# A new order of fc2, gathers, mask comparisons and flag, and a rectification shared by two engines

### What is the reference?

```python
# end of the Swin block
h = jax.nn.gelu(xn @ fc1_w + fc1_b, approximate=False)
h = h @ fc2_w + fc2_b
x = x + h                                                     # in NCHW
# mobile block: 24 -> 144 -> 24 channels
mask = (conv1x1(x, w_mask) + b_mask >= 0)
mask_dilate = maxpool3x3(mask)
s = sigmoid(mean(x, (2, 3)) @ w_sal.T + b_sal)
thr = top_k(s, 72)[0][:, -1:]
vector = (s >= thr)                                           # per image and channel
h = relu(bn(conv1x1(x, w_pw1))) * mask_dilate * vector
h = relu(bn(dwconv3x3(h, w_dw))) * mask * vector
h = bn(conv1x1(h, w_pw2)) * mask
out = x + h
```

### Which lines change?

The last fc2 step now goes ahead of the gathers `w1` and `near` of the first quad. Mask logits 0 and `saliency(1)` go ahead of the first `pw1`, with the mask in banks 2 and 3 in place of 4 and 5. On DVE mask comparison 0 goes ahead of `logits(1)`; comparisons 1 and 2 and the copy of the flag go between the taps of block 2 and those of block 3, which are no longer split. The overflow product on PE goes from the end of block 7 to ahead of mask logits 1. ACT rectifies block 4 ahead of copying the second rest gather. For blocks 5 to 8 ACT's `relu2` does the group `a` = 0 alone, and a new `relu2` on DVE does `a` = 1, with a semaphore `h2_dve` of its own that PE waits for beside `h2_act`.

```diff
@@ -64,6 +64,7 @@
 H1_BUFFER = {0: 0, 1: 1, 4: 2, 5: 3, 6: 0, 7: 1, 8: 2}
 REPLACES = {6: 0, 7: 1, 8: 4}
 RELU2_ORDER = (0, 1, 2, 4, 5, 3, 6, 7, 8)
+SHARED = (5, 6, 7, 8)
 CROWS = CR + 2
 BND, STACKED, TAP0, BN1 = P, P + 1, P + 1 + Q, P + 1 + Q + len(TAPS)
 MIX = BN1 + 1
@@ -215,8 +216,8 @@
             "pool_done pool_spread sal_mm sal_biased sal_tanh sal_step vec_ready place_mm")
         place_ready, select_ready, gather_mm, gathered, over_ready, over_mm, flag_ready = sems(
             "place_ready select_ready gather_mm gathered over_ready over_mm flag_ready")
-        diag_ready, pw1_mm, h1_act, edges_zero, taps_mm, h2_act, taps_dve = sems(
-            "diag_ready pw1_mm h1_act edges_zero taps_mm h2_act taps_dve")
+        diag_ready, pw1_mm, h1_act, edges_zero, taps_mm, h2_act, h2_dve, taps_dve = sems(
+            "diag_ready pw1_mm h1_act edges_zero taps_mm h2_act h2_dve taps_dve")
         mask_mm, mask_ready, last_mm, last_taken, out_ready, h3_copied = sems(
             "mask_mm mask_ready last_mm last_taken out_ready h3_copied")
 
@@ -259,7 +260,11 @@
             return len(PE_BLOCKS) * r + PE_BLOCKS.index(b)
 
         def h2_writes(r, b):
-            return 2 * (BLOCKS * r + RELU2_ORDER.index(b) + 1)
+            done = RELU2_ORDER[:RELU2_ORDER.index(b) + 1]
+            return (2 * BLOCKS - len(SHARED)) * r + sum(1 if d in SHARED else 2 for d in done)
+
+        def h2_shared(r, b):
+            return len(SHARED) * r + SHARED.index(b) + 1
 
         def dve_taps_up_to(r, b):
             return 4 * len(TAPS) * (len(DVE_BLOCKS) * r + DVE_BLOCKS.index(b) + 1)
@@ -579,11 +584,6 @@
             for s in range(STEPS):
                 for k in range(2 * s + RING, min(2 * s + RING + 2, 2 * STEPS)):
                     fc1(k)
-                if s == STEPS - 1:
-                    pe.wait_ge(place_ready, 2)
-                    gather_w1(0, 0, 7)
-                    pe.wait_ge(gelu_done, 2 * STEPS - 2)
-                    gather_near(0, 4)
                 fc2(s)
                 if s == NW:
                     saliency(0)
@@ -638,9 +638,13 @@
                     pe.wait_ge(borders_zero, 4)
                     pe.wait_ge(h1_act, h1_writes(r, rounds_up_to(b)))
                     if b != PE_BLOCKS[0]:
-                        pe.wait_ge(h2_act, h2_writes(r, PE_BLOCKS[PE_BLOCKS.index(b) - 1]))
+                        previous = PE_BLOCKS[PE_BLOCKS.index(b) - 1]
+                        pe.wait_ge(h2_act, h2_writes(r, previous))
+                        if previous in SHARED:
+                            pe.wait_ge(h2_dve, h2_shared(r, previous))
                     elif r:
-                        pe.wait_ge(h2_act, 2 * BLOCKS * r)
+                        pe.wait_ge(h2_act, h2_writes(r - 1, BLOCKS - 1))
+                        pe.wait_ge(h2_dve, h2_shared(r - 1, BLOCKS - 1))
                 for j in ((0, 1, 2, 3), (4, 5, 6, 7, 8))[part]:
                     dy, dx = TAPS[j]
                     for c in range(4):
@@ -681,6 +685,8 @@
 
             def h2_written(r, b):
                 pe.wait_ge(h2_act, h2_writes(r, b))
+                if b in SHARED:
+                    pe.wait_ge(h2_dve, h2_shared(r, b))
 
             def later_mask(r, quad, h, bank):
 
@@ -700,23 +706,28 @@
 
             def overflow():
                 pe.wait_ge(over_ready, 1)
-                nc.tensor.matmul(psum[0:1, 0, 0:1], L("ones"), overs, start=True, stop=True).then_inc(over_mm, 1)
+                nc.tensor.matmul(psum[0:1, 0, BANK - 1:BANK], L("ones"), overs, start=True, stop=True).then_inc(over_mm, 1)
 
             def evacuated(r, n, k):
                 pe.wait_ge(h1_act, h1_writes(r, round_number(n, k)))
 
             def convolve(r):
                 if r == 0:
+                    pe.wait_ge(place_ready, 2)
+                    gather_w1(0, 0, 7)
+                    gather_near(0, 4)
+                    pe.wait_ge(x2_whole, 2)
+                    mask_logits(0, 2)
+                    saliency(1)
                     pe.wait_ge(gathered, copied(0, "near", 0))
                     pw1(0, 0, 0)
+                    pe.wait_ge(mask_ready, 1)
                     pw1(0, 0, 1)
-                    saliency(1)
                     pe.wait_ge(sal_biased, 2)
                     gather_far(0, 4)
                     pw1(0, 0, 2)
                     pw1(0, 0, 3)
                     pe.wait_ge(gathered, copied(0, "far", 0))
-                    mask_logits(0, 4)
                     count_kept(1)
                 else:
                     pe.wait_ge(last_taken, 8 * r)
@@ -735,8 +746,8 @@
                 pw1(r, 1, 0)
                 pw1(r, 1, 1)
                 if r == 0:
-                    pe.wait_ge(mask_ready, 1)
                     pe.wait_ge(place_ready, 4)
+                    pe.wait_ge(gathered, copied(0, "far", 0))
                 taps(r, 0, 0)
                 pw1(r, 1, 2)
                 pw1(r, 1, 3)
@@ -756,12 +767,14 @@
                 pw1(r, 2, 3)
                 if r == 0:
                     evacuated(0, 2, 2)
+                    overflow()
                     mask_logits(1, 0)
                     evacuated(0, 2, 3)
                     mask_logits(2, 2)
                 taps(r, 4, 0)
                 if r == 0:
                     pe.wait_ge(mask_ready, 2)
+                    pe.wait_ge(flag_ready, 1)
                     gather_rest(0, 0)
                 taps(r, 4, 1)
                 if r == 0:
@@ -797,9 +810,6 @@
                     mask_logits(6, 0)
                     pe.wait_ge(mask_ready, 6)
                     mask_logits(7, 2)
-                    pe.wait_ge(mask_ready, 7)
-                    overflow()
-                    pe.wait_ge(flag_ready, 1)
                     pe.wait_ge(mask_ready, 8)
                 else:
                     evacuated(r, 4, 3)
@@ -1020,7 +1030,7 @@
                     act.wait_ge(taps_dve, dve_taps_up_to(r, b))
                 else:
                     act.wait_ge(taps_mm, taps_before(r, b) + 1)
-                for a in range(2):
+                for a in range(1 if b in SHARED else 2):
                     rows = h2[b][:, a::2, :]
                     nc.scalar.activation(rows, rows if b in DVE_BLOCKS else psum[:, 4 + 2 * a:6 + 2 * a, 0:CC], ACT.Relu,
                                          bias=far_col(b, a, BND)).then_inc(h2_act, 1)
@@ -1072,8 +1082,9 @@
                 relu2(r, 2)
                 if r == 0:
                     rest_gathered(0, 0, 0)
+                relu2(r, 4)
+                if r == 0:
                     rest_gathered(0, 1, 2)
-                relu2(r, 4)
                 relu1(r, 3, 0)
                 relu1(r, 3, 1)
                 relu1(r, 3, 2)
@@ -1293,6 +1304,10 @@
                         else:
                             dve.wait_ge(taps_dve, first + 4 * (j - 1) + quarter + 1)
                             nc.vector.scalar_tensor_tensor(sums, h1_rows, weight, sums, ALU.mult, ALU.add).then_inc(taps_dve, 1)
+
+            def relu2(r, b):
+                dve.wait_ge(taps_mm, taps_before(r, b) + 1)
+                nc.vector.tensor_scalar(h2[b][:, 1::2, :], psum[:, 6:8, 0:CC], far_col(b, 1, BND), 0.0, ALU.add, ALU.max).then_inc(h2_dve, 1)
 
             def mask_out(m, bank):
 
@@ -1330,11 +1345,11 @@
                 if r == 0:
                     pool(1)
                     dve.wait_ge(bn_step, 7)
+                    mask_out(0, 2)
                     logits(1)
                     sigmoid(1)
                     own_values(1)
                     choose(1)
-                    mask_out(0, 4)
                     places(1)
                     selections(1)
                     link(nc.vector.tensor_scalar(over, kept, float(CAP), None, ALU.is_gt))
@@ -1342,17 +1357,18 @@
                     dve.wait_ge(borders_zero, 4)
                     dve.wait_ge(gathered, copied(0, "far", 0))
                     taps(0, 2)
-                    taps(0, 3, range(0, 4))
                     mask_out(1, 0)
+                    dve.wait_ge(over_mm, 1)
+                    nc.vector.tensor_copy(flag[:, :], psum[0:1, 0, BANK - 1:BANK]).then_inc(flag_ready, 1)
                     mask_out(2, 2)
-                    taps(0, 3, range(4, len(TAPS)))
+                    taps(0, 3)
+                    relu2(r, 5)
                     mask_out(3, 0)
+                    relu2(r, 6)
                     mask_out(4, 0)
                     mask_out(5, 2)
                     mask_out(6, 0)
                     mask_out(7, 2)
-                    dve.wait_ge(over_mm, 1)
-                    nc.vector.tensor_copy(flag[:, :], psum[0:1, 0, 0:1]).then_inc(flag_ready, 1)
                 else:
                     dve.wait_ge(last_mm, 4 * r)
                     dve.wait_ge(out_stored, 16 * 2 * B * r)
@@ -1362,8 +1378,12 @@
                     dve.wait_ge(gathered, copied(r, "rest", 1))
                     taps(r, 2)
                     taps(r, 3)
+                    relu2(r, 5)
+                    relu2(r, 6)
```

(2 more changed lines are left out.)

### What does the profiler show before the change?

One profiled execution on the slowest core, in us unless ns is written; L12 is line 12 of the kernel. 1 busy time (PEld: TensorE's weight loads), 2 busy tenths in 40 slices (PEclk: granted clock), 3 DMA queues, 4 the chain that ended last, 5 costly groups with the idle time before them and its releaser, 6 DMA issues. The chain is left out here.

```text
span 461.2 us, 16046 instructions
## 1 busy us (share of the span) xinstructions
PE 414.9 (90%) x7134; PEld 253.0 (55%) x7134; DVE 259.8 (56%) x490; ACT 259.0 (56%) x462; POOL 117.8 (26%) x106
## 2 busy tenths in 40 slices
PE   5977999999999999999979989989999697989980
PEld 3434766766777666766645422255685264444540
DVE  0435777777777778877833323634349990003614
ACT  3985667677777777666659978914333403350110
POOL 3203543455454444443410000020008300000000
PEclk9998999999999999999999968965599958999996
DMA  8400000000000000000000000000000000000224
GB/s 340 172 0 1 4 4 1 3 3 1 4 4 3 3 3 2 3 4 3 1 3 1 0 1 0 2 1 1 0 4 4 2 4 1 3 3 3 62 50 108
DMA packets 1511, 9.37 MB, mean 20 GB/s; under 512 B 288, under 2 KB 288, under 8 KB 1184
## 3 DMA queue, kind: packets, MB, share of 16 engines
q1 hardware_dynamic: 1440, 8.32, 5.4%
HBM read 5.91 MB, written 2.41 MB: 18 GB/s over the span
## 5 line engine op out<-in xcount | busy, mean ns | idle before, releaser
L1411 POOL TENSOR_TENSOR arena<-arena 128x588 f32<-128x588 f32 x64 | 75.1, 1174 | 121.2 <-DVE arena L1140 121.1
L649 PE MATMUL psum<-xn_h,dwork 32*32 32x392 f32 x2016 | 65.9, 538 | 3.7 <-ACT arena L1025 2.6
L875 ACT ACTIVATE arena<-arena 128x588 f32<-128x588 f32 x64 | 44.5, 695 | 32.6 <-POOL arena L1411 32.6
L1138 DVE TENSOR_TENSOR arena<-psum,early 128x588 f32<-128x588 f32 x64 | 49.1, 768 | 20.6 <-PE psum L392 19.6
L882 ACT ACTIVATE arena<-psum 98x588 f32<-98x588 f32 x64 | 42.0, 656 | 28.6 <-PE psum L403 28.6
L403 PE MATMUL psum<-early,arena 128*98 128x128 f32 x384 | 55.0, 279 | 2.0 <-ACT arena L882 1.9
L649 PEld LDWEIGHTS psum<-xn_h,dwork 32*32 32x32 f32 x2016 | 39.5, 108 | 24.6 <-issue 14.2
L1140 DVE TENSOR_REDUCE arena<-arena 128x12 f32<-128x588 f32 x64 | 49.0, 766 | 2.2
L392 PE MATMUL psum<-arena 64*49 64x147 f32 x1024 | 46.6, 297 | 2.4 <-DVE arena L1138 2.4
L403 PEld LDWEIGHTS psum<-early,arena 128*98 128x98 f32 x384 | 39.2, 127 | 16.1 <-issue 13.1
L392 PEld LDWEIGHTS psum<-arena 64*49 64x49 f32 x1024 | 28.0, 121 | 22.7 <-issue 17.5
(11 more groups left out here) (133 smaller groups left out, 633.2 us busy)
## 6 DMA issues: line engine op xcount, KB each, us to landing
out<-x SPq DMA_DIRECT2D x16, 147.0 KB
late<-late_in SPq DMA_DIRECT2D x1, 1836.5 KB, 14.1
x<-x_in SPq DMA_DIRECT2D x2, 784.0 KB, 5.6
x<-x_in SPq DMA_DIRECT2D x1, 1568.0 KB, 10.2
early<-early_in SPq DMA_DIRECT2D x1, 538.0 KB, 5.5
early<-early_in SPq DMA_DIRECT2D x1, 256.5 KB, 2.8
```

Source lines behind the costliest of these rows:

```text
L649: mm = nc.tensor.matmul(psum[Q * c:Q * (c + 1), 4 + 2 * (quarter % 2) + quarter // 2, 0:CC], diag[number % 2][rows, Q * j:Q * (j + 1)], h1 ...
L875: nc.scalar.activation(score[p], score[p], ACT.Exp).then_inc(p_ready, 1)
L1138: nc.vector.tensor_tensor(score[p].rearrange("p (b n) -> p b n", b=2), psum[:, 0:2, 0:UC // 2], rel, ALU.add).then_inc(s_biased, 1)
L1411: nc.gpsimd.tensor_tensor(v, v, top, ALU.subtract).then_inc(s_shifted, 1)
```

### How fast was the old version?

| what | us |
|---|---|
| time, median of 3 runs (lowest, highest) | 464.81 (463.28, 466.39) |
| the profiled execution's own time | 463.01 |
| its span in the profile | 461.2 |
| PE busy | 414.9 (90%) |
| DVE busy | 259.8 (56%) |
| ACT busy | 259.0 (56%) |
| POOL busy | 117.8 (26%) |

### Faster or slower?

Faster: a run takes 3.9% less time than it did.

The new kernel takes 446.62 us (median of 4 runs, 445.69 to 447.39) against 464.73 us for the kernel before, measured in turn with it: 18.1 us less, a ratio of 0.961 with a 95% interval of 0.957 to 0.965. The profiled executions took 446.17 us (span 444.3) and 463.01 us (span 461.2). Beside the first four experiments the kernel before took 462.9 to 466.7 us in 21 of 25 runs and 456.7 to 459.8 us in four, at a higher mean granted clock (0.929 to 0.938 against 0.919 to 0.929), so the table of experiments gives medians of all runs beside ratios that rest on the fastest runs.

A forecast was written before the change was run, and what follows sets the result against it. The prediction took TensorE to bound the kernel's tail, nearly always busy from 300 us on. Its terms, 2.0 + 7.0 + 4.9 + 0.7 + 1.3 + 0.2 = 16.1 us less, gave 448.7 us, range 440 to 456.

The forecast's parts named there:

- the first part of the order: At 302 to 330 us: with fc2 moved into TensorE's 2.25 us stop, everything behind comes about 2 us sooner.
- The two waits and their half clock: At 361 to 390 us: waits of 4.35 and 2.60 us go (7.0 us), and slow work behind them (4.9 us).
- fc2 in the idle stretch ahead of the first gather: Last fc2, 1.54 us at half clock, fills TensorE's 2.25 us wait for VectorE's selections: 2.0 us in the sum.
- a shorter half clock: If the half clock of 303 to 332 us also shortens, the kernel could take 438 us; outside the sum.
- Shared rectification at blocks 5 and 6: Sharing halves a wait only where TensorE stands for it; estimated at 1.3 us for blocks 5 and 6.
- Ahead of the last products: TensorE stands 1.81 us before the last products; shared rectification was to take 0.7 us of it.
- The flag: TensorE's wait for the flag was to yield 0.2 us, since the last comparison ends nearly as late.
- The slower outcome: Moved thin gathers prolong the first half clock until 361 us: some 26 us more, near 475 us; slower by over 1%: 0.02.

The follow-up runs named there:

- the first four experiments: Four kernels, each the kernel before plus: comparisons and block 4's rectification moved, 452.18 us; fc2, logits and saliency moved, 459.79; rectification shared, 462.63; 17 spare products, 460.37.
- the first part of the order alone: Kernel before with only last fc2 ahead of the gathers, mask logits 0 and saliency 1 ahead of first pw1, mask comparison 0 ahead of logits 1: 459.79 us.

### Why was the prediction right, and where its terms missed?

The forecast was 16.1 us less, 448.7 us; measured were 18.1 us less, 446.62 us. The main cause is the one that it named: two waits of TensorE in the middle of the mobile block (4.35 and 2.60 us), and the half clock behind each of them, which made the same work 5.3 us slower. One was for a mask comparison that stood behind four taps on VectorE, the other for block 4's rectification, which ScalarE did only after copying a gather. A kernel with these two moves alone took 452.2 us, against a median of 464.4 us for the kernel before run in turn with it: 12.2 of the 18.1 us. That the total came within 2 us is in part luck, as the term for the first part of the order came out at twice its size, mostly through a higher clock that the sum did not count (3.9 us).

- **The two waits and their half clock**, forecast 7.0 + 4.9 = 11.9 us: right. From block 4's taps to the rest block's `pw1` the two traces show 27.78 us before and 15.55 us after, 12.23 us less; 6.95 us of it are the waits and 5.3 us the slow work. That the slow work was caused by standing still was shown by filling the first wait with 17 spare products: the gather behind it started as late as before, but it took 1.38 us in place of 2.52, and the 160 products took 4.52 us in place of 6.87. Only a wait of 0.34 us was left, and the median time of the kernel fell by 4.0 us (464.4 to 460.4). The forecast took 4.9 us for the slow work and left out the thin gather products, 1.06 us against 0.70. The Trainium skill, page "TensorE: Matmul & The Clock Gate", section "What's actually happening", says that the gate knows only half and full rate, set by how busy the array has been. The trace agrees on the two levels, with 6.87 us against 4.52 us for the same 160 products, partly run at each: the granted clock was 0.50 from 373 to 378 us and 0.93 from 378 to 380 us. The filled wait agrees with the second half of the sentence, but in the kernel with the first part of the order alone the clock also fell (0.61 from 320 to 322 us) while the profile shows TensorE busy throughout.
- **fc2 in the idle stretch ahead of the first gather**, forecast 2.0 us: mis-sized, and its reason accounts for the smaller part. The forecast said that fc2 fills the idle stretch, so that everything behind it comes 2 us sooner. The stretch from the first counting of channels to the second quad's `w1` gather shrank by 4.25 us (42.33 to 38.08), and with this part alone it was 38.21 us. That kernel's ten runs took 458.2 to 460.2 us in six and 462.6 to 464.1 us in four, against a median of 464.4 us, so its gain of 4.6 us by the medians is not steady. Of the 4.25 us only 0.39 us are less standing still (1.50 us with this part alone). TensorE's wait ahead of the gathers did fall from 2.25 to 0.76 us, but the choice of channels for the second quad now comes too late, and TensorE stands 1.55 us for it (0.46 us with this part alone). VectorE waited 2.47 us in that choice for a tanh that ScalarE does only behind the rectification of the first `pw1`. The other 3.86 us are the same 569 products done faster: the half clock, which lasted from 303 to 334 us before (the forecast read 332), is broken by full clock from 316 to 323 us. The forecast named a shorter half clock as possible, and let it stand outside the sum.
- **Shared rectification at blocks 5 and 6**, estimated at 1.3 us: near. A wait of 0.71 us behind block 5's rectification is gone and one of 0.98 us behind block 6's fell to 0.18, 1.5 us together. Both waits changed in the same way with the shared rectification alone. VectorE had finished block 3's taps at 380.4 us, as the forecast needed (by 382), and started its half at 381.6, when the taps on TensorE ended.
- **Ahead of the last products**, forecast 0.7 us: 0.6. TensorE stands 1.22 us in place of 1.81, and now for VectorE, whose half takes 1.03 us to ScalarE's 0.91. Shared rectification alone was worth 1.8 us by the medians (462.6 against 464.4 us).
- **The flag**, forecast 0.2 us: 0.06 at most, and it was not run alone. TensorE's wait between block 7's taps and the first output products was 1.06 us for the flag and is 1.13 us for the last mask comparison; the whole stretch fell from 7.68 to 7.62 us.
- **The slower outcome** that the forecast feared, a half clock prolonged by the thin gathers through blocks 0 and 1, did not come: the clock was full from 334 us in both kernels. Of its kind there was only a small one in the kernel with the first part alone, where 128 products of block 1 took 5.00 us in place of 3.66.

By their medians the parts alone sum to 12.2 + 4.6 + 1.8 = 18.6 us, near the 18.1 us of the whole, though the 4.6 and the 1.8 are uncertain. What stays open is why the clock came back at 316 us in the new order: there the mask logits, `saliency` and `pw1` follow one another without the gap of 0.47 us that lay at 315 us before, but no run varied that alone. Open is also 0.6 us of the 1.41 us at block 6: the 128 products there took 4.28 us before and 3.66 us after at full clock. In the kernels that did not share the rectification they took 4.28 us three times, 3.65 us with the filled wait and 4.8 us in two pieces with the comparisons moved, and with the sharing alone 4.48 us. The products behind block 8 came 0.90 us sooner, of which 0.59 us are the shorter wait and 0.3 us are not explained.

### What carries over to other kernels?

Price a stop of TensorE with the work behind it: read the same group of products after the stop and elsewhere, and add the difference to the wait (here 4.35 us of waiting cost 8.2 us). Where one engine's long chain (here 36 tap instructions of a block on VectorE) holds a short result that another waits for, put the short one ahead, and check that the delayed chain still ends before its reader arrives. When a step is moved ahead on one engine, look for what the next engine of its chain does first: here `saliency` went ahead on TensorE and its tanh did not on ScalarE, and by the rows this is where TensorE's new wait of 1.55 us comes from. When an engine's step is split over two to shorten a wait, the gain is set by the slower half, here 0.6 us of a wait of 1.81.

### What did the runs show of the hardware?

The same stop did not bring the same half clock. Behind a stop of 2.59 to 2.60 us, the same 128 products took 4.99 us in the kernel before, 5.03 with the first part of the new order, 6.04 with the comparisons moved, 6.20 with the rectification shared and 3.66 (full clock) with the earlier wait filled. A stop of 1.55 us, at 322 us in the new kernel and with only thin products (128x5) behind it, was followed by half clock too. Nor did every fall follow a stop: in the kernel with the first part alone the granted clock was 1.00 from 318 to 320 us and 0.61 from 320 to 322 us, and TensorE was busy for all of these 4 us. What decides in each case is not shown.
